# An expert mixture: the gate weights multiplied into the experts' outputs instead of their input

**Trace summary.** How to read it: one execution, slowest core, us unless ns; L and a number is a source line. 1 busy time by engine, 2 the same in 40 slices (tenths; PEclk the granted TensorE clock), 3 DMA queues, 4 the chain that set the end, 5 groups by cost and what they waited for, 6 DMA issues and landing times.

```text
span 419.2 us, 10883 instructions
## 1 busy us (share of the span) xinstructions
PE 387.3 (92%) x3699; PEld 298.7 (71%) x3699; DVE 240.5 (57%) x1045; ACT 181.5 (43%) x565; POOL 146.0 (35%) x347
## 2 busy tenths in 40 slices
PE   5988899999999898999999999899799999999796
PEld 2544556555555488999999978777567777777685
DVE  3176687787788653222225537875346777776445
ACT  1325666666665642222352532101245555554354
POOL 1247778777767540000020141030023333333310
PEclk8699999999999999999999999999889999999999
DMA  8220000000185112444434400000000000000002
GB/s 269 72 106 12 10 8 9 15 9 8 22 278 179 39 41 75 152 152 139 137 107 149 151 2 2 0 2 2 0 2 0 3 2 1 3 2 0 2 25 77
DMA packets 18743, 23.69 MB, mean 57 GB/s; under 512 B 3042, under 2 KB 10370, under 8 KB 18690
## 3 DMA queue, kind: packets, MB, share of 16 engines
q1 hardware_dynamic: 17538, 21.83, 16.3%
q10 hardware_dynamic: 1152, 1.18, 0.9%
HBM read 21.96 MB, written 1.05 MB: 55 GB/s over the span
## 4 chain that ended last, share of the span: by engine, by line
PE 58%; issue 16%; DVE 12%; POOL 7%; ACT 5%; DMA 1%; POOLq 1%; SPq 0%; DVEq 0%; ACTq 0%
PE ps L458 14%; PE ps L465 7%; PE ps L527 6%; PE ps L337 6%; DVE nsh L780 5%; PE ps L354 4%; POOL rs L1111 3%; PE ps L1171 3%; DVE rdn L786 2%; POOL qk L1104 2%; PE ps L431 2%; ACT pth L638 2%; PE ps L512 2%; PE ps L330 2%; PE ps L445 1%
## 5 line engine op out<-in xcount | busy, mean ns | idle before, releaser
L780 DVE CUSTOM_DVE_ANT_0 nsh<-causal,ps 128x128 f32<-128x128 f32 x256 | 55.8, 283 | 8.5 <-PE ps L337 7.1
L833 DVE TENSOR_TENSOR hid<-gel,ps 128x512 f32<-128x512 f32 x32 | 22.0, 687 | 58.0 <-ACT gel L695 58.0
L695 ACT ACTIVATE gel<-ps 128x512 f32<-128x512 f32 x32 | 19.1, 597 | 61.4 <-PE ps L458 61.4
L638 ACT ACTIVATE pth<-ps 128x512 f32<-128x512 f32 x64 | 34.5, 596 | 23.0 <-PE ps L342 22.9
L272 POOL TENSOR_SCALAR_AFFINE_SELECT pth<-pth 128x512 f32<-128x512 f32 x64 | 39.3, 640 | 10.6 <-ACT pth L638 9.8
L337 PE MATMUL ps<-kbd,qkr 32*128 32x512 f32 x128 | 36.1, 636 | 5.9 <-DVE nmh L780 5.9
L1104 POOL TENSOR_TENSOR qk<-rtm 128x256 f32<-128x256 f32 x16 | 11.6, 727 | 73.3 <-DVE rtm L1410 73.3
L458 PE MATMUL ps<-xx,swi 128*128 128x128 f32 x256 | 31.7, 277 | 1.5 <-DVE hid L833 1.5
L527 PE MATMUL ps<-we,sc 128*128 128x128 f32 x256 | 32.8, 281 | 0.0
L458 PE MATMUL ps<-xx,ewi 128*128 128x128 f32 x256 | 31.8, 277 | 0.8 <-issue 0.8
L258 POOL TENSOR_SCALAR kbd<-qkr,own 128x128 f32<-128x128 f32 x64 | 22.7, 374 | 28.3 <-DVE qkr L823 28.3
(11 more groups left out here) (187 smaller groups left out, 882.4 us busy)
## 6 DMA issues: line engine op xcount, KB each, us to landing
ewi<-in_ewi SPq DMA_DIRECT2D x32, 256.0 KB, 2.8
ewo<-in_ewo SPq DMA_DIRECT2D x16, 256.0 KB, 3.4
mk<-in_masks SPq DMA_DIRECT2D x16, 64.5 KB, 1.8
vs<-in_v SPq DMA_DIRECT2D x16, 64.0 KB, 1.8
out_dram<-fin SPq DMA_DIRECT2D x8, 128.0 KB, 1.8
xx<-in_xt SPq DMA_DIRECT2D x1, 768.0 KB, 8.3
kt<-in_kt SPq DMA_DIRECT2D x1, 768.0 KB, 9.8
wsub<-in_wsub SPq DMA_DIRECT2D x1, 516.0 KB, 3.8
```

Source lines behind the costliest of these rows:

```text
L638: act.activation(pth[:, m % 2, HQ * g:HQ * (g + 1), :], turned_bank(m, g).rearrange("p (j q) -> p j q", j=HQ), ACT.Exp, scale=-1.0).then_i ...
L780: ins = dve.tensor_tensor_reduce(nsh[:, g % 2, j, :], causal[:, :], bank[3 + g % 2][:, j * P:(j + 1) * P], 1.0, -3 * NEG, ALU.add, ALU.min ...
L833: dve.tensor_tensor(hid[:, t % 2, w, :], gel[:, w, :], room[2 * w + 1], ALU.mult).then_inc(b_hid[w], 1)
```

**Timings so far.**

- time, median of 3 runs: 421.11 us (420.61 to 421.41)
- profiled execution, its own time: 420.97 us
- its span in the profile: 419.2 us
- TensorE (PE) busy: 387.3 us, 92%
- VectorE (DVE) busy: 240.5 us, 57%
- ScalarE (ACT) busy: 181.5 us, 43%
- GpSimd (POOL) busy: 146.0 us, 35%

**Reference program.**

```python
def _L0_ffn_ref(x, Wg, bg, We, be):
    gate = jax.nn.softmax(x @ Wg + bg, axis=-1)
    topk_vals, topk_idx = jax.lax.top_k(gate, TOP_K)          # TOP_K = 2
    onehot = jax.nn.one_hot(topk_idx, NUM_EXPERTS, dtype=gate.dtype)   # NUM_EXPERTS = 8
    gate_sparse = jnp.einsum('bsk,bske->bse', topk_vals, onehot)
    gate_sparse = gate_sparse / jnp.sum(gate_sparse, axis=-1, keepdims=True)
    y = jnp.einsum('bsi,eoi->bseo', x, We) + be[None, None, :, :].transpose(0, 1, 2, 3)
    out = jnp.einsum('bseo,bse->bso', y, gate_sparse)
    return out
...
x = x + _L0_ffn_ref(_L0_cond2_ref(x, ...), L0_ffn_Wg, L0_ffn_bg, L0_ffn_We, L0_ffn_be)
x = x + _L1_attn_ref(_L1_cond_ref(x, ...), ...)
```

**Change tried.** Each tile's experts are computed from the plain input, `c2t` against `we`, in three matmuls (experts 0 to 2, expert 7, experts 3 to 6), and a fourth adds the bias from the turned float32 weights. VectorE multiplies experts 0 to 2 out of PSUM by the position's weight and sums them with `xx` and the bias (`summed`). ScalarE multiplies the other five by theirs (`scaled_last`, `scaled_next`), GpSimd sums these five (`five`), and VectorE adds the two sums (`mixed`). The spread weights, their splitting into bf16 parts and the scaled inputs are gone; the order of the steps on the engines is new. `OWN` is 3; the new constant `four` is a 0/1 mask that picks the tile within a group of four. Declarations of buffers and semaphores are left out here.

```diff
-    def spread(t):
-
-        return (room[6], room[7]) if t % 2 == 0 else (room[2], room[3])
+
+    OWN = 3
+
+    def first_experts(t):
+        return room[6] if t % 2 == 0 else room[2]
+
+    def next_experts(t):
+        return room[7] if t % 2 == 0 else room[3]
+
+    last_expert, turned_x = room[0][:, 0:P], room[0][:, P:2 * P]
 
     block = on.block
...
-        def apart_by_expert(i):
-
-            pool.wait_ge(c_gt, i + 1)
-            for e in range(NE):
-                ins = pool.tensor_scalar(gbd[:, i, e, :], gst[:, i, :], load["own8"][:, e:e + 1], 1.0, ALU.mult, ALU.mult)
-            ins.then_inc(c_bd, 1)
-
+        def five(t):
+
+            pool.wait_ge(c_s, t + 1)
+            pool.tensor_tensor(par[:, t % 2, :, :], scl[:, t % 2, 0:2, :], scl[:, t % 2, 2:4, :], ALU.add).then_inc(c_par, 1)
+            pool.wait_ge(c_par, 2 * t + 1)
+            pool.tensor_tensor(par[:, t % 2, 0, :], par[:, t % 2, 0, :], par[:, t % 2, 1, :], ALU.add).then_inc(c_par, 1)
+            pool.wait_ge(c_par, 2 * t + 2)
+            ge(pool, c_xs, t - 1)
+            pool.tensor_tensor(fivesum[:, t % 2, :], par[:, t % 2, 0, :], scl[:, t % 2, 4, :], ALU.add).then_inc(c_sum, 1)
+
+        for i in range(4):
+            pool.tensor_scalar(own_be[:, i, :], be[0:64, :], load["four"][0:64, i:i + 1], 1.0, ALU.mult, ALU.mult).then_inc(b_bias, 1)
         scale_shared(0)
-        apart_by_expert(0)
-        apart_by_expert(1)
+        five(0)
         scale_shared(1)
-        apart_by_expert(3)
+        for t in range(1, B):
+            five(t)
 
     @block.tensor
...
         def turn_weights(g):
-            pe.wait_ge(b_ones, 2)
-            pe.wait_ge(c_part, PARTS * (g + 1))
-            for i in range(2):
-                four = gsp[:, 8 * g + 4 * i:8 * g + 4 * i + 4, :, :].rearrange("p b q e -> p (b q e)")
-                ins = pe.transpose(small(g)[1][:, P + 64 * i:P + 64 * (i + 1)].bitcast(BF16), four, identb[:, :])
-            ins.then_inc(c_tp, 1)
-
-        def spread_weights(t):
-
-            r = slice(32 * (t % 4), 32 * (t % 4) + 32)
-            if t // 4 == 2:
-                pe.wait_ge(c_bd2, 1)
-            else:
-                ge(pe, c_bd, (1, 2, 2, 3)[t // 4])
-            ge(pe, c_sc, 2 * (t - 1))
-            for j in range(2):
-                ins = pe.matmul(spread(t)[j], ones[r, :], gbd[r, t // 4, 4 * j:4 * j + 4, :], start=True, stop=True)
-            ins.then_inc(c_gb, 1)
-
-        def experts(t):
-            r = slice(32 * (t % 4), 32 * (t % 4) + 32)
-            to = room[t % 2][:, 0:P]
-            ge(pe, c_xs, t - 1)
-            ge(pe, c_xt, t - 1)
-            for q in range(PARTS):
-                pe.matmul(to, gst[r, t // 4, :], bep[r, q, :], start=(q == 0), stop=False)
-            if t == 1:
-                gate_logits(1)
-            for e in range(NE):
-                if e % 4 == 0:
-                    pe.wait_ge(c_sc, 2 * t + e // 4 + 1)
-                ins = pe.matmul(to, sc[:, t % 2, e, :], load["we"][:, e * P:(e + 1) * P], start=False, stop=(e == NE - 1))
-            ins.then_inc(c_y, 1)
+            lo, hi = GROUPS[g]
+            pe.wait_ge(c_g, g + 1)
+            pe.transpose(small(g)[1][0:64, P:2 * P], gs[:, lo:hi, :].rearrange("p b e -> p (b e)"), ident[:, :]).then_inc(c_tp, 1)
+
+        def experts_first(t):
+            ge(pe, c_a, t - 1)
+            pe.wait_ge(b_c, t + 1)
+            pe.matmul(first_experts(t)[:, 0:OWN * P], c2t[:, t, :], load["we"][:, 0:OWN * P], start=True, stop=True)
+
+        def bias_of(t):
+            r = slice(t % 8 // 4 * 32, t % 8 // 4 * 32 + 32)
+            pe.wait_ge(c_gt, t // SPLIT + 1)
+            pe.matmul(first_experts(t)[:, OWN * P:(OWN + 1) * P], gst[r, t // SPLIT, :], own_be[r, t % 4, :],
+                      start=True, stop=True).then_inc(c_za, 1)
+
+        def experts_last(t):
+            ge(pe, c_s7, t)
+            ge(pe, c_xt, t - 3)
+            pe.matmul(last_expert, c2t[:, t, :], load["we"][:, (NE - 1) * P:NE * P], start=True, stop=True).then_inc(c_z7, 1)
+
+        def experts_next(t):
+            ge(pe, c_s, t - 1)
+            pe.matmul(next_experts(t), c2t[:, t, :], load["we"][:, OWN * P:(NE - 1) * P], start=True, stop=True).then_inc(c_zb, 1)
 
         def turn(t):
-            ge(pe, c_xs, t + 1)
-            ge(pe, c_xt, t - 1)
-            pe.transpose(room[t % 2][:, P:2 * P], xx[:, 0, t, :], ident[:, :]).then_inc(c_xp, 1)
+            pe.wait_ge(c_xs, t + 1)
+            ge(pe, c_xt, t)
+            pe.wait_ge(c_s7, min(t + 4, B))
+            pe.transpose(turned_x, xx[:, 0, t, :], ident[:, :]).then_inc(c_xp, 1)
 
 
...
                 pe.wait_ge(b_hid[1], B)
-                pe.wait_ge(b_bias, PARTS)
+                pe.wait_ge(b_bias, 4)
                 pe.wait_ge(c_L, 1)
-                pe.wait_ge(c_gt, 2)
-                spread_weights(0)
+                experts_first(0)
             if t >= 2:
                 ge(pe, b_est, t - 2)
                 down(t - 1, 0, ewo[:, (t - 1) % 2])
             if t == SPLIT + 6:
                 turn_weights(0)
 
+        experts_last(0)
+        experts_next(0)
+        bias_of(0)
         for t in range(B):
-            if t + 1 < B and t + 1 != SPLIT:
-                spread_weights(t + 1)
-            experts(t)
-            if t + 1 == SPLIT:
-                spread_weights(t + 1)
-            if t >= 1:
-                turn(t - 1)
-            if t == 0:
-                gate_hidden(1)
+            if t == 1:
+                gate_logits(1)
             if t == 3:
                 logits(1, 0)
             if t == 4:
                 logits(1, 1)
-            if t == 6:
+            if t == 7:
                 turn_weights(1)
+            if t + 1 < B:
+                experts_first(t + 1)
+                experts_last(t + 1)
+                experts_next(t + 1)
+                bias_of(t + 1)
+            if t == 0:
+                gate_hidden(1)
+            if t >= 2:
+                turn(t - 2)
+        turn(B - 2)
         turn(B - 1)
 
...
         def turned_weights(g):
             act.wait_ge(c_tp, g + 1)
-            for i in range(2):
-                act.activation(gst[:, 2 * g + i, :], small(g)[1][:, P + 64 * i:P + 64 * (i + 1)].bitcast(BF16),
-                               ACT.Copy).then_inc(c_gt, 1)
+            act.activation(gst[:, g, :], small(g)[1][0:64, P:2 * P], ACT.Copy).then_inc(c_gt, 1)
+
+        def scaled_last(t):
+            act.wait_ge(c_z7, t + 1)
+            act.wait_ge(c_g, t // SPLIT + 1)
+            ge(act, c_sum, t - 1)
+            act.activation(scl[:, t % 2, 4, :], last_expert, ACT.Copy, scale=gs[:, t, NE - 1:NE]).then_inc(c_s7, 1)
+
+        def scaled_next(t):
+            act.wait_ge(c_zb, t + 1)
+            for e in range(OWN, NE - 1):
+                ins = act.activation(scl[:, t % 2, e - OWN, :], next_experts(t)[:, (e - OWN) * P:(e - OWN + 1) * P], ACT.Copy,
+                                     scale=gs[:, t, e:e + 1])
+            ins.then_inc(c_s, 1)
+
+        def turned_input(t):
+            act.wait_ge(c_xp, t + 1)
+            act.activation(xx[:, 1, t, :], turned_x, ACT.Copy).then_inc(c_xt, 1)
 
...
 
         for t in range(B):
+            scaled_last(t)
+            if t >= 3:
+                turned_input(t - 3)
+            scaled_next(t)
             if t == 0:
                 gate_exp(1)
             if t == 1:
                     act.activation(est[:, 1, b, :], est[:, 1, b, :], ACT.Copy, scale=wg[:, 1, b:b + 1]).then_inc(b_sh1, 1)
             if t == 4:
                 route_exp(1)
-            if t == 6:
+            if t == 7:
                 turned_weights(1)
-            ge(act, c_xp, t + 1)
-            act.activation(xx[:, 1, t, :], room[t % 2][:, P:2 * P], ACT.Copy).then_inc(c_xt, 1)
+        for t in range(B - 3, B):
+            turned_input(t)
 
...
-        def weight_parts(g):
-
-            lo, hi = GROUPS[g]
-            done = PARTS * g
-            dve.wait_ge(c_g, 2 * g + 1)
-            if g == 0:
-                dve.wait_ge(b_ones, 2)
-            dve.tensor_copy(gsp[:, lo:hi, 0, :], gs[:, lo:hi, :]).then_inc(c_part, 1)
-            dve.wait_ge(c_part, done + 1)
-            dve.tensor_tensor(gr[:, lo:hi, :], gs[:, lo:hi, :], gsp[:, lo:hi, 0, :], ALU.subtract).then_inc(c_g, 1)
-            dve.wait_ge(c_g, 2 * g + 2)
-            dve.tensor_copy(gsp[:, lo:hi, 1, :], gr[:, lo:hi, :]).then_inc(c_part, 1)
-            dve.wait_ge(c_part, done + 2)
-            dve.tensor_tensor(gsp[:, lo:hi, 2, :], gr[:, lo:hi, :], gsp[:, lo:hi, 1, :], ALU.subtract).then_inc(c_part, 1)
-
-        def apart_by_expert(i):
-            dve.wait_ge(c_gt, i + 1)
-            for e in range(NE):
-                ins = dve.tensor_scalar(gbd[:, i, e, :], gst[:, i, :], load["own8"][:, e:e + 1], None, ALU.mult)
-            ins.then_inc(c_bd2, 1)
-
-        def scaled(t):
-            dve.wait_ge(c_gb, t + 1)
-            ge(dve, c_y, t - 1)
-            for j in range(2):
```

(73 more changed lines are left out.)

**Outcome.** Run time went up by 1.1%.

The changed kernel took 426.49 us (median of 4 executions, 424.36 to 427.82) against 421.26 us of the kernel before (420.61 to 423.57): ratio 1.011, 95% interval 1.006 to 1.016. It is slower, where 418.0 us was forecast. The execution that was profiled took 424.36 us against 420.97, with spans of 422.6 and 419.2 us, so the traces show 3.4 us of the loss. In one experiment two of ten executions ran in a slower state (429.69 and 429.88 us); they are left out of its time.

The account below looks back on a forecast made before the run. TensorE was taken to set the mixture's pace; 3.5 to 4 us from later steps, little from the first eight (1 to 2 us returned by removed splitting and spreading), less the longer end, gave roughly 3 us: 418.0 us, range 414.0 to 422.0.

Parts of the forecast that it names:

- TensorE's step: Mixture, per step: without the spreads TensorE needs an estimated 2.3 to 2.4 us, where steps started every 2.87 us.
- VectorE, ScalarE and GpSimd fit under that: Mixture, per step: VectorE about 1.8 us, ScalarE about 2.3, GpSimd 1.65, all under TensorE's 2.4 us.
- The later steps: Mixture after the second group's weights are known: about 0.45 us gained per step, 3.5 to 4 us for eight.
- the end: Behind the last tile: ScalarE copies, GpSimd adds, VectorE add, transpose and copy take about 4 us where it was about 1.
- the first eight steps: Mixture's first half: little gain, as routing, scalings and combining stall a busier engine; removing splitting and spreading returns 1 to 2 us.
- roughly 3: Whole kernel: the forecast's sum of later steps, first eight steps and longer end, roughly 3 us gained.
- The slower kernel that the forecast did allow for: Mixture: ScalarE, GpSimd and VectorE waits chain to steps of 2.9 us or more, longer end stays: 424 us; slower 0.20.

**Why the prediction was wrong.**

The forecast was 418.0 us, about 3 us faster; measured were 426.5 us, 5.2 us slower than 421.3.

**Main cause.** The new mixture steps collide with the making of the second group's weights, which is threaded through the first eight of them. With that part left out of both kernels the change is a gain: 415.2 us against 418.0. That part costs 3.2 us of the mixture in the kernel before and 9.5 us in the changed one. The larger share of the difference comes from GpSimd's adds: cut to 8 columns, with all waits kept, the changed kernel took 419.5 us instead of 426.5, and the first nine tiles 29.8 us instead of 33.6. Of these 3.8 us, 1.0 is a later sum of tile 1, for which VectorE waits; 1.7 is VectorE's own work, which the adds slow while they run beside it (a 64-column step of the routing took 0.50 us instead of 0.23, four combinations 1.67 instead of 1.13), at a place where VectorE is what the others wait for (busy 11.64 us of the 14 from 262 to 276); and 1.1 is TensorE at half clock behind its gaps. That the slowing costs by itself is shown by full-length adds put back behind the cut ones, where nothing waits for their results: the kernel took 423.7 us and the nine tiles 33.1, 1.8 us more before the half clock came back and 1.5 us more behind it. The end behind the last tile lost another 1.0 us to the length of the adds.

**TensorE's step: right.** Three expert matmuls, the bias and a transpose per tile were put at 2.3 to 2.4 us against 2.87; the steps run at 2.45 us. It was also right that VectorE, ScalarE and GpSimd fit under that in a tile without other work.

**The later steps and the end: nearly right.** The forecast gave a gain of 3.5 to 4 us for the later steps and a loss of 3 for the end. From tile 9 to layer 1 the stretch grew by 1.25 us, which is six steps' gain of 0.42 us each, 2.5 us, less 3.8 us at the end. Both were mis-sized by under 1 us or, for the steps, counted over eight of them where six lie there; together this turns a gain of 0.5 to 1 us into a loss of 1.25. The sum itself was also rounded upwards: 3.5 to 4 us of gain, 1 to 2 us for the first eight steps and a loss of 3 make 1.5 to 3 us, not "roughly 3", so 418 us was the best case of its own terms.

**The first eight steps: the step of the prediction that failed.** The forecast saw that routing, scalings and combining would stall engines that carry more work, but set this off against the 1 to 2 us of splitting and spreading that went away, and called the sum a small gain. The first nine tiles grew by 1.1 us, although without the second group's part they shrink by 5.35 (29.33 to 23.98). Against the forecast of 1 to 2 us gained the step came out 2 to 3 us worse, and the interference behind it, 6.3 us, was not sized at all. What was missed is that an engine's slack in the average tile does not help when its order puts a wait of the chain before a link of the mixture. In the kernel before ScalarE had little more than one copy per tile in the mixture, and its waits for the routing (2.8 us at one exponential) held nobody up. Now five expert copies per tile stand in the same order, and TensorE waited 0.4, 0.5 and 1.6 us for a copy behind them. Moving these waits behind the copy did not pay (424.2 us, and the mixture no shorter): TensorE then waited 2.05 us for a copy held by GpSimd's sum of tile 1 instead. Neither reordering tried here gives the time back. The slower kernel that the forecast did allow for, with waits that chain up to a step of 2.9 us or more and end at 424 us, is not what happened: the steps clear of the second group's work run at 2.45 us.

**The clock: not in the forecast at all.** The granted clock fell to 0.50 for some 3 us in the mixture. Spare matmuls in TensorE's gaps kept it at 1.00 there, and TensorE reached the middle of the mixture 1.7 us earlier; the time did not show it (425.2 us), since some of them stood where there was no gap and took 1.15 us back. In layer 1 the half clock was still there at 310 us, where it had been back at 1.00 by 308. What comes behind layer 1's first matmul took 121.1 us instead of 120.4. Over all ten traces this part goes with the mean granted clock from 290 to 325 us: 120.25 to 120.7 us in three traces at 0.90 (the fourth, with the spare matmuls, took 121.6), 120.8 to 121.1 in the five at 0.85, 122.7 in the one at 0.80. That is a correlation; no run kept the clock up there.

**VectorE and GpSimd.** That they hinder each other was not in the forecast, which added their durations from rows in which each was alone. The Trainium skill, "SBUF — State Buffer", section "Who interferes with whom", says it: "A DVE instruction with two SBUF inputs contends with a GpSimd instruction that reads SBUF", and one with at most one SBUF input, outside the modes that use both ports, does not. By that rule, the trace agrees: the routing's and the combining's operations on two SBUF inputs are held by the add beside them (0.50 for 0.23 us), the multiply-adds out of PSUM stay at 0.35 us throughout.

**What stays open.** The traces show 3.4 us of loss, the medians 5.2: the profiled execution was the fastest of the changed kernel's four and had a mean clock of 0.974, the others 0.959 to 0.966. No trace of such an execution of the changed kernel was kept. One of its near copy was, the kernel with the second group's combining moved ahead, at 426.9 us and 0.965: there the mixture begins 1.7 us later than in the changed kernel's trace, behind half clock near 141 us, and 1.6 us more is lost behind layer 1's first matmul, where 0.50 is granted until 316 us. That suggests, and does not show, that the rest of the median loss goes with a lower clock outside the mixture; whether the changed kernel meets it more often than the kernel before, and why it should ahead of its new steps, is not known. Of the 6.3 us of interference, 2.5 remain with GpSimd's adds cut, and how they divide between ScalarE's order and VectorE's load no run separates.

**What to carry to other kernels.**

Before moving work to engines that look idle, look at what else passes through them in that stage in fixed order: a wait that costs nothing on an idle engine holds up everything that is put behind it, and averages over a tile without the side chain do not show it. Run the stage once with the side chain left out of both versions; two runs tell whether the new steps are at fault or the meeting with the chain. And count a two-input GpSimd operation on SBUF as time that VectorE may lose wherever VectorE is the one that is waited for and reads two SBUF operands. When spare matmuls are put in to hold the clock, compare the landmarks before and behind each group of them: here one group cost most of what the others had won.

**What the runs showed of the hardware.**

- A VectorE operation with two SBUF operands that began just after a GpSimd tensor_tensor mostly ended with it, within 0.2 us, though it is shorter alone: 64 columns took 0.79 us beside a 0.72 us add begun 10 ns earlier, and 0.50 us beside a 0.45 us one, against 0.22 to 0.25 alone. In other pairs, with starts 0 or 10 ns apart, VectorE's add kept its 0.28 us and the GpSimd add took 0.58 to 0.60 instead of 0.45. Beside the same adds a VectorE reduction with one operand stayed at 0.22 us, and multiply-adds with one operand in PSUM at 0.35 us.
- Cut from 128 to 8 columns a GpSimd add went from 0.46 to 0.20 us and the 256-column one from 0.73 to 0.22 us.
- TensorE's half clock (1.2 GHz) came in the mixture after stretches in which it idled in several gaps, none over 0.54 us in the changed kernel and up to 2.3 us in others, and not at the same place in kernels that differ by a reordering (264, 273, 261 us). With the gaps filled it did not come there, nor with the cut adds, where gaps of 0.43, 0.54 and 1.17 us remained.
- A float32 matmul of 512 columns took 0.86 us of the chain, four of 128 columns with their weight loads 0.99 (1.98 for eight): with one stationary operand kept the experts' 1024 columns take 1.78 us of a step (0.65, 0.27 and 0.86) instead of 1.98, which is half of the step's gain; the other half came from what is around them (0.67 us instead of 0.89).
